# Feed-forward and attention stages joined into one block, with a re-paced feed-forward stage

### Which function is being tuned?

```
xn = layernorm(x)                                   # x: 2 x 1024 x 512
qkv = xn @ w_qkv.T                                  # 16 query heads, 4 key/value heads, D = 128
q, k = rope(layernorm(q, qn_g, qn_b)), rope(layernorm(k, kn_g, kn_b))
attn = softmax(causal(q @ k.T / sqrt(128))) @ v     # each key/value head serves 4 query heads
s = attn @ w_o.T
# feed-forward, HID = 1408; W = (wq - 128) * scale[:, None], wq integers from 0 to 63
g = silu(qlinear(silu(qlinear(xn, gate)) * qlinear(xn, up), down))
out = x + s * g
```

### Which lines change?

One block holds both stages now: each engine runs its feed-forward program and then its attention program, and waits only on semaphores. All 44 chunks are unrolled. The four x tiles of the first group are normalised together, each turned into a bank of its own. A weight's high part is rounded straight from the integers by ScalarE (with the zero point as bias), and its low part comes from the integers in one VectorE operation; the separate subtraction is gone. Low parts of even weights are or-ed on VectorE, those of odd weights are squared and summed on ScalarE. Eight weights are prepared ahead and then five a chunk, so that the verdict falls into chunk index 5 and chunks from index 6 on can take two passes. The staging of the attention's weights, 1.5 a chunk, runs from chunk 6 to 32. The first attention item takes batch 1, whose x tiles still lie in the feed-forward's buffer, and its weights and the tables are loaded beside the last group.

```diff
--- before.py
+++ after.py
...
+SLOTS = TG * NC
+JUDGED = 6
+WEIGHTS = [("g", 0), ("u", 0)] + [w for c in range(1, NC) for w in (("g", c), ("u", c), ("d", c - 1))] + [("d", NC - 1)]
+STAGED = QKV_TILES + H
+OPENING = 8
+TURN_CHUNKS = ((2, 4, 7, 9), (2, 4, 6, 8), (2, 4, 6, 8), ())
+FfnStage = namedtuple("FfnStage", "pool sp act dve pe xT gate_done up_done yscaled stage_out g_out staged_on")
+def weights_in(s):
+    if s < 0:
+        return list(range(OPENING))
+    return [i for i in range(OPENING + 5 * s, OPENING + 5 * s + 5) if i < len(WEIGHTS)]
+def staged_in(s):
+    at = s - JUDGED
+    if at < 0:
+        return []
+    return [j for j in range((3 * at + 1) // 2, (3 * (at + 1) + 1) // 2) if j < STAGED]
+def tiles_turned(s):
+    g, c = divmod(s, NC)
+    return [(g + 1) * TPG + n for n, at in enumerate(TURN_CHUNKS[g]) if at == c] if 0 <= s < SLOTS else []
...
-        wgT = sb("wgT", [P, 2, KC, HID], F32R)
-        wuT = sb("wuT", [P, 2, KC, HID], F32R)
-        wdT = sb("wdT", [P, 2, NC, DIM], F32R)
-        xT = sb("xT", [P, 2, TPG, 2, KC, P], F32R)
...
+        wgT = sb("wgT", [P, NC, 2, KC, P], F32R)
+        wuT = sb("wuT", [P, NC, 2, KC, P], F32R)
+        wdT = sb("wdT", [P, NC, 2, DIM], F32R)
...
+        bits = gbuf[:, 0, :].bitcast(I32)
+        findings = gbuf[:, 1:3, :].rearrange("p t n -> p (t n)")[:, 0:DIM + len(WEIGHTS) // 2]
+        squares = gbuf[:, 3, :]
...
-        def all_walks(engine, body, weights_are_in=lambda: None):
-            body(None)
-            body(0)
-            weights_are_in()
-            with engine.Fori(1, TG - 1) as tg:
-                body(tg)
-            body(TG - 1)
...
+            def rstd_of(k, n):
+                at = slice(k % TPG, k % TPG + n)
+                pool.wait_ge(moments_done, k + n)
+                pool.tensor_tensor(veps[:, at], moments[:, at, 1], eps_col[:, :].to_broadcast([P, n]), ALU.add).then_inc(veps_done, n)
+                pool.wait_ge(veps_done, k + n)
+                pool.tensor_tensor(rstd[:, at], veps[:, at], minus_half[:, :].to_broadcast([P, n]), ALU.pow).then_inc(rstd_done, n)
...
+            def load_raw(r):
+                if r >= RAW_RING:
+                    sp.wait_ge(lo_done, r - RAW_RING + 1)
...
+            for s in range(SLOTS):
+                for k in tiles_turned(s + 2):
+                    rstd_of(k, 1)
+                low_of_h(s)
...
+            store_xT(0)
+            for s in range(SLOTS):
+                g, c = divmod(s, NC)
+                for k in tiles_turned(s + 3):
+                    load_x(k)
+                for r in weights_in(s + 1):
+                    load_raw(r)
+                for j in staged_in(s + 1):
+                    load_raw(len(WEIGHTS) + j)
+                for j in staged_in(s):
+                    store_staged(j)
+                for k in tiles_turned(s):
+                    if k % TPG == TPG - 1:
+                        store_xT(k // TPG)
+                if c == 1 and g > 0:
+                    store_gates(g - 1)
+                if g == TG - 1:
+                    beside_last(sp, c)
+            store_gates(TG - 1)
...
+            def high_of_weight(i):
+                if i == 0:
+                    act.wait_ge(consts_zero, 5)
+                act.wait_ge(raw_in[i % RAW_RING], 16 * (i // RAW_RING + 1))
+                act.activation(weight_place(i, 0), raw_tile(i).bitcast(I32), ACT.Identity,
+                               bias=minus_zero_point[:, :], scale=1.0).then_inc(hi_done, 1)
...
+            def squares_of_odd_low(i):
+                act.wait_ge(lo_done, i + 1)
+                act.wait_ge(odd_squares, i // 2)
+                at = DIM + i // 2
+                act.activation(squares.rearrange("p (c n) -> p c n", c=KC), weight_place(i, 1).bitcast(F32), ACT.Square,
+                               accum_out=findings[:, at:at + 1]).then_inc(odd_squares, 1)
...
+            highs(weights_in(-1)[:4], [])
+            for k in range(TPG):
+                high_of_x(k)
+                highs(weights_in(-1)[4 + k:5 + k], [])
+            for s in range(SLOTS):
+                g, c = divmod(s, NC)
+                weights, staged = weights_in(s), staged_in(s)
+                for i in weights_in(s - 1):
+                    if i % 2:
+                        squares_of_odd_low(i)
+                highs(weights[:2], staged[:1])
+                silu(s)
+                if c == 1 and g > 0:
+                    gates(g - 1)
+                highs(weights[2:4], staged[1:])
+                high_of_h(s)
+                for k in tiles_turned(s):
+                    high_of_x(k)
+                highs(weights[4:], [])
             gates(TG - 1)
...
-                    dve.tensor_scalar(raw[:, slot, :], raw[:, slot, :].bitcast(I32), -ZERO_POINT, None,
-                                      ALU.add).then_inc(pre_done, 1)
+            def low_of_weight(i):
+                dve.scalar_tensor_tensor(weight_place(i, 1), raw_tile(i).bitcast(I32), -ZERO_POINT, weight_place(i, 0),
+                                         ALU.add, ALU.subtract).then_inc(lo_done, 1)
+            def even_low_bits(i):
+                low = weight_place(i, 1).bitcast(I32)
+                seen = bits.rearrange("p (c n) -> p c n", c=KC)
+                dve.wait_ge(lo_done, i + 1)
+                if i == 0:
+                    dve.tensor_copy(seen, low).then_inc(even_bits, 1)
+                else:
+                    dve.wait_ge(even_bits, i // 2)
+                    dve.tensor_tensor(seen, seen, low, ALU.bitwise_or).then_inc(even_bits, 1)
...
+            def lows(weights, staged):
+                for n, i in enumerate(weights):
+                    low_of_weight(i)
+                    if n and weights[n - 1] % 2 == 0:
+                        even_low_bits(weights[n - 1])
+                if weights and weights[-1] % 2 == 0:
+                    even_low_bits(weights[-1])
+                for j in staged:
+                    low_of_staged(j)
+            def judge():
+                dve.wait_ge(even_bits, (len(WEIGHTS) + 1) // 2)
+                dve.tensor_scalar(findings[:, 0:DIM], bits, 0.0, None, ALU.not_equal).then_inc(judged, 1)
+                dve.wait_ge(judged, 1)
+                dve.wait_ge(odd_squares, len(WEIGHTS) // 2)
+                dve.tensor_reduce(any_low[:, :], findings, AX_X, ALU.max).then_inc(any_low_done, 1)
...
+            for s in range(SLOTS):
+                g, c = divmod(s, NC)
+                weights, staged = weights_in(s), staged_in(s)
+                if c == 1 and g > 0:
+                    scale_y(g - 1)
+                for k in tiles_turned(s + 2):
+                    stats_of(k)
+                lows(weights[:2], staged[:1])
+                for k in tiles_turned(s + 2):
+                    moments_of(k)
+                if s == JUDGED - 1:
+                    judge()
+                gated(s)
+                if s == JUDGED - 1:
+                    dve.wait_ge(counted, 1)
+                    dve.tensor_copy(wide[:, :], prep[:, 0:1]).then_inc(wide_done, 1)
+                lows(weights[2:], staged[1:])
+                for k in tiles_turned(s + 1):
+                    norm_of(k)
+                for k in tiles_turned(s):
+                    low_of_x(k)
...
+                if g == 0:
+                    pe.wait_ge(lo_done, weight_count("gu"[side], c))
+                if c == side == 0:
+                    pe.wait_ge(xlo_done, (g + 1) * TPG)
...
+            def chunk(n, low_weights):
+                hidden(n, 0, low_weights)
+                hidden(n, 1, low_weights)
+                for k in tiles_turned(n):
+                    turn(k)
+                if n == JUDGED - 1:
+                    pe.wait_ge(any_low_done, 1)
+                    pe.wait_ge(xlo_done, TPG + 2)
+                    pe.matmul(prep[:, 0:1], ones[:, :], any_low[:, :], start=True, stop=True).then_inc(counted, 1)
+                if n > 0:
+                    down(n - 1, low_weights)
+            def after_judged(low_weights):
+                for n in range(JUDGED, SLOTS):
+                    chunk(n, low_weights)
+                down(SLOTS - 1, low_weights)
+            for k in range(TPG):
+                turn(k)
+            for n in range(JUDGED):
+                chunk(n, True)
             pe.wait_ge(wide_done, 1)
             has_low = pe.alloc_register("has_low")
             pe.reg_load(has_low, wide[0:1, 0:1])
             with pe.If_ne(has_low, 0):
-                after_first(True)
+                after_judged(True)
             with pe.Else():
-                after_first(False)
+                after_judged(False)
...
+        def sp_beside_ffn(sp, c):
+            done = (TG - 1) * NC + WT_CHUNKS
+            if c == WT_CHUNKS:
+                sp.wait_ge(ffn.gate_done, done)
+                for slot in range(2):
+                    sp.wait_ge(ffn.stage_out[slot], 16 * ffn.staged_on(slot))
+            if WT_CHUNKS <= c < WT_CHUNKS + 3:
```

(118 more changed lines are left out.)

583 lines of the change are left out of this document (208 added, 375 removed).

### Where does the old version spend its time?

How to read it: one execution, slowest core, us unless ns; L and a number is a source line. 1 busy time by engine, 2 the same in 40 slices (tenths; PEclk the granted TensorE clock), 3 DMA queues, 4 the chain that set the end, 5 groups by cost and what they waited for, 6 DMA issues and landing times.

```text
span 1493.3 us, 21903 instructions
## 1 busy us (share of the span) xinstructions
PE 1363.3 (91%) x7394; PEld 1162.4 (78%) x7394; DVE 1053.1 (71%) x2620; ACT 777.9 (52%) x1732; POOL 559.4 (37%) x606
## 2 busy tenths in 40 slices
PE   4886898994578999999999999999999999999996
PEld 3665776883457888888888888888888888888884
DVE  5674444442359787787888779798878878887874
ACT  2231333342336665666666566556666666666652
POOL 1111222221435436434543644364453436345411
PEclk9998999997779999999999999999999999999998
DMA  5223455564315305312430452353135115211312
GB/s 155 84 85 114 167 221 187 205 234 162 113 39 153 99 23 133 122 43 62 145 92 29 119 165 72 107 170 113 43 100 163 43 31 155 93 43 43 114 64 98
DMA packets 118603, 164.32 MB, mean 110 GB/s; under 512 B 18656, under 2 KB 68320, under 8 KB 117984
## 3 DMA queue, kind: packets, MB, share of 16 engines
q1 hardware_dynamic: 118496, 162.96, 35.0%
HBM read 125.05 MB, written 37.88 MB: 109 GB/s over the span
## 4 chain that ended last, share of the span: by engine, by line
PE 61%; DVE 10%; issue 1%; ACT 1%; SPq 1%; DMA 1%; POOL 0%; POOLq 0%; DVEq 0%
PE s_ps L1213 12%; PE a_ps L1237 12%; PE s_ps L1193 12%; PE y_ps L1252 9%; PE t_ps L1226 8%; PE s_ps L1194 6%; PE s_ps L1201 2%; DVE heads L1116 1%; DVE pbuf L1130 1%; DVE heads L1110 1%; DVE pT L1137 1%; DVE heads L1115 1%; DVE lb L1144 1%; SPq L913 1%; DVE q L1122 1%
## 5 line engine op out<-in xcount | busy, mean ns | idle before, releaser
L1193 PE MATMUL s_ps<-wT,xt 128*128 128x512 f32 x768 | 277.3, 403 | 28.6 <-DMA wT<-wqkvT_scratch 26.7
L1053 ACT CAST pT<-t_ps 128x512 fp32r<-128x512 f32 (+2 forms) x384 | 181.4, 499 | 171.2 <-PE t_ps L1226 168.4
L1137 DVE TENSOR_TENSOR pT<-t_ps,pT 128x512 fp32r<-128x512 f32 (+2 forms) x384 | 214.1, 572 | 46.0 <-ACT pT L1053 45.8
L1130 DVE CUSTOM_DVE_ANT_0 pbuf<-s_ps,hide 128x256 f32<-128x256 f32 (+7 forms) x256 | 191.2, 752 | 44.0 <-PE s_ps L1213 32.4
L1194 PE MATMUL s_ps<-wT,xt 128*128 128x256 f32 x768 | 217.0, 283 | 0.0
L1046 ACT ACTIVATE pbuf<-pbuf,least 128x256 f32<-128x256 f32 (+7 forms) x256 | 199.5, 782 | 28.1 <-DVE least L1130 27.1
L1213 PE MATMUL s_ps<-k_low,q 128*128 128x512 f32 (+2 forms) x768 | 202.3, 374 | 9.5 <-DVE least L1130 5.0
L1252 PE MATMUL y_ps<-woT,aT 128*128 128x512 f32 x768 | 191.6, 399 | 6.3 <-POOL aT L1010 3.9
L1193 PEld LDWEIGHTS s_ps<-wT,xt 128*128 128x128 f32 x768 | 146.2, 190 | 63.5 <-issue 28.0
L1237 PE MATMUL a_ps<-pT,v_low 128*128 128x512 f32 (+2 forms) x768 | 188.4, 367 | 1.4 <-DVE lb L1144 0.9
L1226 PE MATMUL t_ps<-ident,pbuf 128*128 128x128 f32 x1152 | 170.7, 273 | 0.4 <-DVE pT L1137 0.3
(11 more groups left out here) (104 smaller groups left out, 2197.5 us busy)
## 6 DMA issues: line engine op xcount, KB each, us to landing
xt<-xT_scratch SPq DMA_DIRECT2D x64, 512.0 KB, 4.4
wT<-wqkvT_scratch SPq DMA_DIRECT2D x48, 512.0 KB, 6.6
lb<-l_scratch SPq DMA_DIRECT2D x64, 256.0 KB, 3.9
woT<-woT_scratch SPq DMA_DIRECT2D x32, 512.0 KB, 5.2
wqkvT_scratch<-stage SPq DMA_DIRECT2D x24, 512.0 KB, 2.9
xT_scratch<-xT SPq DMA_DIRECT2D x4, 2048.0 KB, 6.9
woT_scratch<-stage SPq DMA_DIRECT2D x16, 512.0 KB, 2.9
raw<-in_wqkv SPq DMA_DIRECT2D x24, 256.0 KB, 3.3
```

Of the source, the lines that this page charges most:

```text
L1053: act.copy(pT[:, k % PT_RING, 0, c:], t_ps[:, k % 2, c:]).then_inc(pthi_done, 1)
L1130: dve.tensor_tensor_reduce(weights(u, t, 0, cols(t, u)), s_ps[:, slot, 0:cols(t, u)], hide[:, NST * P - cols(t, u):], 1.0, HIDDEN, ALU.add ...
L1137: dve.tensor_tensor(pT[:, k % PT_RING, 1, c:], t_ps[:, k % 2, c:], pT[:, k % PT_RING, 0, c:], ALU.subtract).then_inc(ptlo_done, 1)
L1193: pe.matmul(s_ps[:, slot, 0:REP * D], lhs, wT[:, wp, c, 0:REP * D], start=first, stop=final)
```

### How long did it take before?

| | us |
|---|---|
| median of 3 runs | 1493.83 (1493.31 to 1494.3) |
| the profiled execution, its own time | 1495.07 |
| span of its trace | 1493.3 |
| PE busy | 1363.3 (91%) |
| DVE busy | 1053.1 (71%) |
| ACT busy | 777.9 (52%) |
| POOL busy | 559.4 (37%) |

### What was predicted before the run?

TensorE was taken as the limit, at its own pace only in the last two groups. Attention starting near 302 us instead of 380, plus 1113 less 2, gave about 1413; 2 for staging traffic made 1415 us, range 1401 to 1435.

### Faster or slower?

New time over old: 0.9407, so faster.

The changed kernel takes 1404.28 us (1403.44 to 1404.73, 4 runs) against 1493.57 us of the kernel before beside it: ratio 0.9407, 95% interval 0.9389 to 0.9426. The forecast was 1415 us, 1401 to 1435.

A forecast was written before the change was run, and what follows sets the result against it.

The forecast's parts named there:

- earlier verdict: Feed-forward stage: two-pass form starts at chunk 6 instead of 11, so 64 of 1188 matmuls go, 14 us.
- The hand-over: Between feed-forward and attention: nearly all of 27 us goes, since weights and tables arrive beside the last group.
- What held the first group: First feed-forward group: VectorE's preparation of weights holds TensorE to 72 matmuls in 20 us, against 90 settled.
- The additions to the pace: Feed-forward: about 26 us added: x turning 5, weight load 6, verdict and branch 7, clock dips, group turns, last chunk 8.
- The pace itself: Feed-forward: 1124 matmuls at the settled 0.222 us each take 250 to 255 us.
- denser staging traffic: Added to the total of about 1413 us: 2 us for denser transfers of staged weights.
- The start: Feed-forward beginning: the first matmul's start is kept at 22 us.
- warm start: Attention: about 2 us less than 1113, since its first 5 us had run at clock 0.51.
- The rival: Staging 1.5 tiles a chunk starves ScalarE, 2 to 3 us per chunk over 27; near 1500 us; slower given 0.02.

### Why was the prediction right, and which of its steps were off?

**The main cause.** TensorE no longer stands still. Of the 90.6 us between the two profiled spans, 26.6 lie between the stages (26.7 to 0.1 us), 13.6 are 60 matmuls that an earlier verdict drops (0.227 us each in the kernel before), and the other 44.6 of the feed-forward stage's 58.2 us are gaps (37.4 to 3.8 us, so 33.6) and 11.0 us of matmuls that took less time: the mean granted clock rose from 0.95 to 1.00, and against it stand some 6 us by which the settled pace is slower in the new kernel. Taken one by one, in runs that each undo or remove one thing, the loads beside the last group are worth 20.2 us, the earlier verdict 16.3 and the wait for normalised x tiles 22.9.

**The hand-over: right.** The prediction took the whole gap of 27 us off. With only the loads of the attention's weights and tables put back behind the last store, the kernel took 1424.43 us, 20.2 more than 1404.28, and TensorE waited 19.2 us for them. The other 7.5 us of the old gap are, by the timeline of the kernel before, 3.2 us of table and x loads ahead of the weights and 4.0 us by which the weights themselves came more slowly. By the same two timelines the end of the block was no more than the wait for the last stores: 6.0 us from TensorE's last matmul to the next block, against 5.8 us until the stores had landed in the joined kernel.

**The earlier verdict: right, with a wrong count.** The prediction counted 64 of 1188 matmuls and 14 us. They are 60 of 1184; the 1124 that it left are right. With the verdict at chunk index 10 instead of 5 the kernel took 16.3 us more: 60 matmuls at 0.232 us are 13.9, the stand behind the verdict (TensorE's time without a matmul until the branch is through) was 2 us longer, and the eight matmuls behind it took 1.7 us more.

**What held the first group: half of the reason.** The prediction said that VectorE's preparation of weights held it. In the first group of the kernel before, TensorE waited 8.8 us for weights (4.6 of them in one wait, ahead of the second chunk) and 8.3 us in 3 waits for the normalised x tile, whose statistics, root on GpSimd and normalisation were done in one go, shortly before the tile was turned. In the window of 20 us from which the prediction read the first group's pace, 2.8 of 3.7 us of waits are for that tile and 0.7 for weights. Behind the verdict there are another 10.2 us of such waits, 18.5 in all. With this wait nearly taken out of the kernel before (2.8 us left), by using the statistics of the tile before, it went from 1492.31 to 1469.38 us, and its verdict came 11.1 us earlier. These 22.9 us are the largest single part of the feed-forward stage's gain that a run isolates, and the prediction did not name it: the change computes the statistics two chunks and the normalisation one chunk ahead of the turning. The prediction came out near the truth all the same, because it took TensorE's pace in the settled groups as the new pace of the whole stage, whatever the gaps were; that the waits for x would go too was not argued, and in this the result was luck.

**The additions to the pace: too large.** The prediction added 26 us to the time of 1124 matmuls: 5 for turning, 6 for weight work on VectorE, 7 for verdict and branch, 8 for clock dips, group turns and the last chunk. Measured were about 5 for turning (a turn adds about 0.4 us, 12 of them), 0 for the weights (TensorE fully busy from 40 to 60 us with VectorE at 94%), 2.4 for the stand behind the verdict (8.6 before; about 3 us of the fall are down matmuls that now run between the verdict and the branch, and the cause of the rest is open), 2.0 for the first twelve matmuls (4.94 us instead of 2.96), and 1.3 of gaps in all at the group turns and the last chunk. No gap in the stage was longer than 2.4 us, and the granted clock was 1.00 in every window of 20 us. In all, 12 us stand against the 26.

**The pace itself: too fast.** The prediction took 0.222 us a matmul, 250 to 255 us in all, from a window that counted 90 in 20 us with those that straddle its edges. By the starts, a settled chunk of 24 matmuls took 5.44 us in the kernel before, 0.227 us each, and takes 5.57 us in the changed kernel, 0.232 us each, so 1124 take 261. The two errors partly cancel: 280 us foretold for the stage, 273.1 measured.

**Where the 10.7 us of the miss lie.** 1415 us were foretold and 1404.28 measured. The attention began at 293.0 us instead of 302, its own time fell by 3.6 us instead of 2, and the 2 us set aside for denser staging traffic are in no gap of TensorE. These come to 12.6 us. Against them stand 1.8 us by which a kernel's time is more than the span of its trace, in which the prediction added up.

**Weight preparation in the new kernel.** VectorE's relief does matter there: with the separate subtraction of the zero point put back on VectorE the kernel took 14.3 us more, and TensorE waited 6.85 us for one x tile behind it.

**The start and the attention.** The first gate matmul came at 19.8 us instead of the assumed 22. The attention took 3.6 us less, 2 were foretold for a warm start; but with the loads put back behind the stage it started at about half clock and took 1110.1 us against 1109.7, which is 0.4 us for a warm start. That is no more than the attention varies by: it took 1108.7 and 1109.9 us in two runs that changed the feed-forward stage alone and started it at 1.00. The rest of the 3.6 us was not traced. Four tiles in, TensorE waits for the normalised heads in either kernel (10.6 and 10.8 us at the longest), which may hide how fast the products ahead of it ran; that was not tried.

**The rival.** The prediction's way to a slower kernel was that staging the attention's weights, 1.5 tiles a chunk, starves ScalarE. ScalarE did wait 13.2 us for stores of staged weights in the changed kernel, and transfers ran at 330 GB/s, but TensorE has no gap from 120 to 280 us: ScalarE's waits ended before a product needed it.

### What carries over to other kernels?

Where a matmul waits for a chain that crosses engines twice, compute the chain one or two steps ahead; VectorE's busy share does not show such a wait (35% in a window where the chain, put into the tile's own chunk, kept TensorE waiting 4 us at each tile), the row of what the matmul engine waited for does. Price such a wait with the matmuls behind it: when 12.6 us of gaps were taken out of the kernel before, its matmuls took another 10.8 us less, and the mean granted clock of the stage rose from 0.95 to 0.97. And what loads before the next stage can be issued as soon as its buffers are free, which may need the buffers laid out anew; the end and start of a block cost 6.0 us here, as much as the wait for the last stores, and the loads that stood behind it 20.7.

### What did the runs show of the hardware beyond what was expected?

The longer TensorE stood still for an x tile, the longer the eight down matmuls behind it took. Settled they take 1.98 to 2.00 us. After a wait of 1.42 us, in the kernel before with the statistics of the tile before, they took 2.10, hardly more than the 2.08 that they take behind a tile turned without a wait. After 3.32 us in the kernel before they took 3.24, and after 4.12 us in the changed kernel with the late normalisation 3.58. The levels behind the mean of a window are 1.2 and 2.4 GHz. The Trainium skill, "TensorE: Matmul & The Clock Gate", section "What's actually happening", has the same two levels, and the trace agrees: the window from 370 to 375 us in the kernel before, without a whole matmul, showed 0.50, and the settled windows show 1.00.

VectorE's operation for the low part of staged weights takes 0.69 us in the median, but twice that beside GpSimd. From the timeline of the kernel after:

```profile
69.08 1.29 POOL L220 TENSOR_TENSOR hT<-hf,hT 128x512 fp32r<-128x512 f32 x1 [2.80 <-ACT hT L346]
69.56 1.36 DVE L420 TENSOR_TENSOR stage<-raw,stage 128x512 fp32r<-128x512 f32 x1 [1.14 <-ACT stage L322]
```

The Trainium skill, "SBUF — State Buffer", section "SBUF: two separate sides", says that a VectorE operation with two SBUF inputs and a GpSimd operation that reads SBUF exclude each other for a whole instruction. This pair agrees: the VectorE operation ends 0.55 us after GpSimd's, near the 0.69 us that it takes alone. The normalisation of an x tile shows the same lengthening: 0.55 us in the median in the kernel before, and 1.48 us for the tile whose wait fell into the first group's window from 60 to 80 us, where GpSimd's operation on hT began 0.07 us ahead of it. About 0.9 of the 2.8 us that TensorE waited for that tile are this.

The gate and up matmuls of the changed kernel are slower, with the clock at 1.00 in both. The first two rows are of the kernel before, the last two of the kernel after:

```profile
339.13 1.98 PE L577 MATMUL gu<-xT,wgT 128*128 128x512 f32 x8
340.95 1.98 PE L577 MATMUL gu<-xT,wuT 128*128 128x512 f32 x8
```

```profile
267.34 2.03 PE L520 MATMUL gu<-xT,wgT 128*128 128x512 f32 x8
269.21 2.03 PE L520 MATMUL gu<-xT,wuT 128*128 128x512 f32 x8
```

Eight of them start 1.82 us apart before and 1.87 us after, and a chunk takes 5.44 and 5.57 us; over 1124 matmuls that is about 6 us given back. The layout of the weights and the places of the buffers changed, and which of these does it was not tried.
